# Gate and up products interleaved with attention units in an attention and gated feed-forward kernel on eight cores

## What was changed

The second stage now also makes the queries, keys and values of all heads and stores them to DRAM (qscr, kscr, vscr); attention loads a head at a time. Attention's units are interleaved with whole 32-matmul tiles of the gate and up products (16 for G, 16 for U, 512 rows each), spread by product_time, 176 such pairs over 640 units; their hidden values go to DRAM (hscr). Scores have two buffers in place of three, gate and up one bank each; the lag is four units in place of six. Silu there is built from a Tanh. The last stage keeps down and output projection, eight row tiles to a weight load in place of four, with weights cast as they are loaded and not from a bfloat16 copy.

```diff
-LAG = 6
-NP, NPT, NS = 5, 7, 3
+LAG = 4
+NP, NPT = 4, 6
...
-    d16 = dt("d16", [4 * 128, NIC * 512], BF16, "Internal")
-    wo16 = dt("wo16", [4 * 128, NH * 512], BF16, "Internal")
+    qscr = dt("qscr", [NH * 128, OWN], BF16, "Internal")
+    kscr = dt("kscr", [NH * 128, S], BF16, "Internal")
+    vscr = dt("vscr", [NH * 128, 32 * VS], BF16, "Internal")
+    hscr = dt("hscr", [2 * 128, NIC * 1024], BF16, "Internal")
...
-                        W = wup[h % 2]
+                    W = wup[h % 2]
+                    g.wait_ge(wup_in[h % 2], 16 * (h // 2 + 1))
+                    for k, (kind, cc) in enumerate(PIECES):
+                        m = h * NPC + k
+                        copied(g, m - 3)
                         for z in range(2):
...
+            def product_time(n):
+                _, i, s_, ns, _ = UNITS[n]
+                w = width(i, s_, ns)
+                return 4 * w + 2 * (w // 128) * 129 + (256 if s_ == ns - 1 else 0)
+
+            def steps():
+                total = sum(product_time(n) for n in range(NU))
+                lead = 4 * product_time(0)
+                ev, done, halves = [], 0, 0
+                for n in range(NU + LAG):
+                    if n < NU:
+                        ev.append(("S", n))
+                        done += product_time(n)
+                    if n >= LAG:
+                        m = n - LAG
+                        ev += [("PV", m), ("merge", m)]
...
+                    due = 2 * NGU * max(0, done - lead) // (total - lead) if n < NU + LAG - 1 else 2 * NGU
+                    if n >= NU - 1:
+                        due = 2 * NGU - (NU + LAG - 1 - n)
+                    due += due % 2
+                    while halves < due:
+                        ev.append(("G" if halves % 2 == 0 else "U", halves // 2))
+                        halves += 1
+                return ev
...
+                            t = u // 2
+                            g.wait_ge(h_set, u + 1)
+                            e.dma_start(out=hscr[(hf // 2) * 128:(hf // 2 + 1) * 128, i * 1024:(i + 1) * 1024],
+                                        in_=hst[t % 3][:]).then_inc(h_out[t % 3], 16)
...
+                            g.wait_ge(hd_in[h % 2], 80 * (h // 2 + 1))
+                            g.wait_ge(pads_set, min(h, 1) + 1)
+                        if n >= 2:
+                            g.wait_ge(act_done, EXP[n - 2])
+                        P = r3(ps_s[n % 2][:], 2)
...
+                        u = ev_[1]
+                        i, hf = u // 4, u % 4
+                        if ev_[0] == "G":
+                            g.wait_ge(gu_in[i % 2], 32 * (i // 2 + 1))
+                            g.wait_ge(xc_in[hf], 16)
+                            g.wait_ge(tg_set, u)
+                            bk, W = ps_g, gw[i % 2]
+                        else:
+                            g.wait_ge(h_set, u)
+                            bk, W = ps_u, uw[i % 2]
+                        for dc in range(NDC):
+                            mm = e.matmul(bk[:], W[:, dc * 128:(dc + 1) * 128], xc[hf][:, dc * 512:(dc + 1) * 512],
+                                          start=(dc == 0), stop=(dc == NDC - 1))
+                        mm.then_inc(gu_mm, 1)
                 g.wait_ge(pv_done, NU)
+                g.wait_ge(gu_mm, 2 * NGU)
                 e.nop().then_inc(stage_done, 1)
...
+                        u = ev_[1]
+                        i, t = u // 4, u // 2
+                        g.wait_ge(th_set, u + 1)
+                        g.wait_ge(h_set, u)
+                        e.scalar_tensor_tensor(tg[:], th[u % 2][:], 1.0, ps_g[:], ALU.add, ALU.mult).then_inc(tg_set, 1)
+                        if u % 2 == 0:
+                            g.wait_ge(h_out[t % 3], 16 * (t // 3))
+                        g.wait_ge(tg_set, u + 1)
+                        e.scalar_tensor_tensor(hst[t % 3][:, (u % 2) * 512:(u % 2 + 1) * 512], ps_u[:], gu[:, i:i + 1],
+                                               tg[:], ALU.mult, ALU.mult)._wait_ge(gu_mm, 2 * u + 2).then_inc(h_set, 1)
                 g.wait_ge(merged, NU)
                 g.wait_ge(inv_set, NH * NB)
...
-                        e.activation(dst, src, AF.Copy)._wait_ge(
-                            piece_done, h * NPC + k + 1).then_inc(act_done, 1)
+                    elif ev_[0] == "G":
+                        u = ev_[1]
+                        g.wait_ge(tg_set, u - 1)
+                        e.activation(th[u % 2][:], ps_g[:], AF.Tanh, scale=gh[:, u // 4:u // 4 + 1])._wait_ge(
+                            gu_mm, 2 * u + 1).then_inc(th_set, 1)
                 g.wait_ge(act_done, n_act)
...
+                                    in_=hscr[g2 * 128:(g2 + 1) * 128, j * 4096:(j + 1) * 4096]).then_inc(hd2_in[j], 16)
...
+                    e.dma_start(out=wo[:, z * 2048:(z + 1) * 2048],
+                                in_=wo_d[db * 128:(db + 1) * 128, z * 2048:(z + 1) * 2048]).then_inc(wo_in, 16)
+
...
-                                    if hh == NH - 1:
-                                        mm.then_inc(w_mm, 1)
+                for b_ in range(8):
+                    g2 = b_ // 4
+                    for ic in range(NIC):
+                        q = b_ * 11 + ic // 4
+                        if ic % 4 == 0:
+                            g.wait_ge(dw_in[q % 4], 16 * (q // 4 + 1))
+                            g.wait_ge(hd2_in[ic // 4], 16 * (g2 + 1))
+                        for tt in range(8):
+                            if ic == 0:
+                                g.wait_ge(r_set, 8 * (b_ - 1) + tt + 1)
+                            mm = e.matmul(bk[tt][:], hdn[:, ic * 1024 + tt * 128:ic * 1024 + (tt + 1) * 128],
+                                          dw[q % 4][:, (ic % 4) * 512:(ic % 4 + 1) * 512],
+                                          start=(ic == 0), stop=(ic == NIC - 1))
+                            if ic == NIC - 1:
+                                mm.then_inc(d_mm, 1)
...
+                    g.wait_ge(wo_in, 64 * (b_ + 1))
+                    for tt in range(8):
+                        g.wait_ge(oc_in[tt // 4], 16 * (g2 + 1))
+                        g.wait_ge(y_set, 8 * b_ + tt + 1)
+                        for hh in range(NH):
+                            mm = e.matmul(bk[tt][:], oc[tt // 4][:, hh * 512 + (tt % 4) * 128:hh * 512 + (tt % 4 + 1) * 128],
+                                          wo[:, hh * 512:(hh + 1) * 512], start=(hh == 0), stop=(hh == NH - 1))
+                        mm.then_inc(w_mm, 1)
```

More of the change, by code:

```diff
@@ L539, in a_scalar, with head_tiles @@
                 e.nop().then_inc(stage_done, 1)
[L541 to L546, removed]
+        cctx = gctx.enter_context(ExitStack())
+        sbc = lambda n, sh, d: cctx.enter_context(nc.sbuf_tensor(n, sh, d))
+        kk, vv, qn, qp = [None] * 2, [None] * 2, [None] * 2, [None] * 2
+        gw, uw = [None] * 2, [None] * 2
+        def head_tiles(i):
+            kk[i] = sbc(f"kk{i}", [128, S], BF16)
+            vv[i] = sbc(f"vv{i}", [128, 32 * VS], BF16)
+            qn[i] = sbc(f"qn{i}", [128, OWN], BF16)
+            qp[i] = sbc(f"qp{i}", [128, OWN], BF16)
+            gw[i] = sbc(f"gw{i}", [128, D], BF16)
+            uw[i] = sbc(f"uw{i}", [128, D], BF16)
+        head_tiles(0)
+        pads_set, hd_in, gu_in = sem("pads_set"), sems("hd_in", 2), sems("gu_in", 2)
         with ExitStack() as ctx:
@@ new lines, in build @@
+            qst = [sb(f"qst{z}", [128, 512], BF16) for z in range(2)]
+            stg = [sb(f"stg{k}", [128, 1024], BF16) for k in range(6)]
+            stv = [sb(f"stv{k}", [128, 8 * VS], BF16) for k in range(4)]
+            ps_r = [ps(f"ps_r{i}", [128, 512], F32) for i in range(2)]
+            ps_p = [ps(f"ps_p{i}", [128, 1024], F32) for i in range(3)]
+            csq_in, wqr_in, qp_out = sem("r_csq_in"), sems("r_wqr_in", 4), sems("r_qp_out", 2)
+            kv_in, wup_in, st_out = sems("r_kv_in", 8), sems("r_wup_in", 2), sems("r_st_out", 10)
@@ new lines, in landing, with load_head @@
+            def landing(m):
+                k = m % NPC
+                src = ps_p[m % 3]
+                if k < 6:
+                    return stg[k][:], src[:]
+                return r3(stv[k - 6][:], 8)[:, :, 0:128], r3(src[:], 8)
+            def load_head(e, h):
+                rows = slice(h * 128, (h + 1) * 128)
+                i = h % 2
+                e.dma_start(out=qn[i][:], in_=qscr[rows, :]).then_inc(hd_in[i], 16)
+                for z in range(2):
+                    row = ((h // 4) * 2 + z) * 128 + 32 * (h % 4)
+                    e.dma_start(out=qp[i][z * 32:(z + 1) * 32, :], in_=qpscr[row:row + 32, :]).then_inc(hd_in[i], 16)
+                e.dma_start(out=kk[i][:], in_=kscr[rows, :]).then_inc(hd_in[i], 16)
+                e.dma_start(out=vv[i][:], in_=vscr[rows, :]).then_inc(hd_in[i], 16)
@@ L582, in r_gp @@
-                for u in range(16):
+                e.memset(qp[0][64:128, :], 0.0).then_inc(pads_set, 1)
```

(246 more changed lines are left out.)

548 lines of the change are left out of this document (136 added, 412 removed).

## What the kernel has to compute

```python
xn = layernorm(x)                                  # x: 4 x 4096 x 2048
q_c = rms_norm(xn @ wq_down.T)                     # rank 1536
q_nope, q_pe = q_c @ wq_up.T, rope(q_c @ wq_rope.T)   # 16 heads, 128 + 64
kv_c = rms_norm(xn @ wkv_down.T)                   # rank 512
k_nope, v = split(kv_c @ wkv_up.T)                 # 16 heads, 128 + 128
k_rope = rope(xn @ wk_rope.T)                      # 64, shared by the heads
s = softmax(causal(q @ k.T * scale)) @ v           # float32 softmax
s = s.reshape(...) @ wo.T
h = silu((xn @ gate_w.T) * gate_s) * ((xn @ up_w.T) * up_s)   # 5632 wide
g = silu((h @ down_w.T) * down_s)
out = x + s * g
```

## The kernel as it stood

| What | Value |
|---|---|
| Time, median of 3 (lowest) | 4277.33 us (4274.8) |
| Profiled execution | 4243.12 us, span 4241.6 us |
| Granted clock of the cores | 0.962 to 0.967 |
| PE, DVE, ACT, POOL busy | 87%, 35%, 28%, 13% |
| PE busy from 0 to 470 us | 271.33 us |
| PE busy from 900 to 1400 us | 433.20 us |
| PE busy from 2300 to 2450 us | 148.32 us |
| First and last rotary product (L606) | 588.3 and 672.4 us |
| First up-projection piece | 680.24 us |
| Wait for the first gate and up tiles, begins | 2071.98 us |
| PE waits for gate and up tiles, 678 to 2200 us | 37.7 us, of which one of 33.7 |
| Elementwise product of the gated unit (L1116), one | 751 ns |
| Load of an activation table on ACT, one | 1283 ns |

### Its profile

The page is one execution under the profiler, slowest core; times in us unless marked ns, Lnnn a source line. Parts: engine busy times, 40 slices in busy tenths (PEclk is TensorE's granted clock), DMA queues, the critical chain, the costliest instruction groups (busy, mean ns, idle before and its releaser), DMA issues.

```text
span 4241.6 us, 60554 instructions; the slowest of 8 cores (4190.5 to 4241.6 us)
## 1 busy us (share of the span) xinstructions
PE 3700.4 (87%) x22128; PEld 1890.2 (45%) x22128; DVE 1479.6 (35%) x3106; ACT 1188.0 (28%) x1591; POOL 536.3 (13%) x743
## 2 busy tenths in 40 slices
PE   0787678878889888888599999997999999999898
PEld 0333334555555555555344444443444444444343
DVE  1444434767777777678401111000001111100000
ACT  1222203656666666567301000000000101000000
POOL 0221122111111111111111111000000000000001
PEclk9898889999999999999899999998999999999999
DMA  9544453887888888877887787865554444436554
GB/s 187 133 116 126 123 135 64 127 111 127 128 136 130 128 126 142 117 130 131 172 126 118 125 135 122 183 192 203 180 179 110 75 75 80 76 79 190 184 185 141
DMA packets 783216, 566.77 MB, mean 134 GB/s; under 512 B 689744, under 2 KB 698192, under 8 KB 773072
## 3 DMA queue, kind: packets, MB, share of 16 engines
q1 hardware_dynamic: 711840, 318.04, 36.6%
q0 software_dynamic: 42288, 171.46, 23.1%
q10 hardware_dynamic: 28800, 73.41, 5.8%
HBM read 499.34 MB, written 73.40 MB: 135 GB/s over the span
## 4 chain that ended last, share of the span: by engine, by line
PE 64%; DVE 14%; DMA 13%; issue 5%; ACT 3%; SPq 1%; POOL 0%; DVEq 0%; ACTq 0%; POOLq 0%
PE bk L1065 26%; PE bk L1080 13%; DVE nmx L888 9%; PE bk L1098 5%; PE ps_s L821 4%; DMA pt<-pp 3%; PE ps_mm L361 3%; DMA dw<-d 2%; DMA xt<-xn 2%; PE ps_kv L361 2%; DMA uw<-upP 2%; PE ps_r L606 2%; PE ps_s L851 2%; PE ps_s L854 2%; PE ps_s L833 2%
## 5 line engine op out<-in xcount | busy, mean ns | idle before, releaser
L927 ACT ACTIVATE pp<-ps_s,bia,scq 128x1024 bf16<-128x1024 f32 (+3 forms) x640 | 686.2, 1075 | 363.6 <-DVE bia L891 161.9
L888 DVE TENSOR_REDUCE nmx<-ps_s 128x1 f32<-128x1024 f32 (+3 forms) x640 | 676.5, 1057 | 310.8 <-PE ps_s L854 195.9
L1065 PE MATMUL bk<-xc,gw 128*128 128x512 bf16 x2816 | 645.2, 383 | 49.6 <-DMA uw<-upP 46.2
L1080 PE MATMUL bk<-dw,hdn 128*128 128x512 bf16 x2816 | 619.0, 382 | 47.0 <-DMA dw<-d 45.5
L1065 PE MATMUL bk<-xc,uw 128*128 128x512 bf16 x2816 | 636.5, 379 | 0.0
L1116 DVE SCALAR_TENSOR_TENSOR hdn<-bk,us_s,sg 128x512 bf16<-128x512 f32 x176 | 131.9, 751 | 1143.1 <-PE bk L1065 1060.1
L1065 PEld LDWEIGHTS bk<-xc,gw 128*128 128x128 bf16 x2816 | 276.8, 99 | 390.8 <-issue 66.0
L1080 PEld LDWEIGHTS bk<-dw,hdn 128*128 128x128 bf16 x2816 | 276.2, 98 | 387.9 <-issue 63.3
L1151 ACT ACTIVATE sg<-bk,gs_s 128x512 f32<-128x512 f32 x176 | 120.8, 687 | 1111.2 <-PE bk L1065 1065.5
L1065 PEld LDWEIGHTS bk<-xc,uw 128*128 128x128 bf16 x2816 | 275.5, 98 | 332.3
L871 PE MATMUL ps_o<-vv,pt 128*128 128x129 bf16 x4352 | 358.8, 221 | 72.0 <-DMA pt<-pp 67.4
(11 more groups left out here) (100 smaller groups left out, 2734.6 us busy)
## 6 DMA issues: line engine op xcount, KB each, us to landing
dw<-d SPq DMA_DIRECT2D x176, 512.0 KB, 4.8
gw<-gateP POOLq DMA_DIRECT2D x88, 512.0 KB, 6.4
uw<-upP POOLq DMA_DIRECT2D x88, 512.0 KB, 9.0
xb<-xk ACTq DMA_DIRECT2D x32, 1024.0 KB, 6.0
wo_s<-wo SPq DMA_DIRECT2D x16, 2048.0 KB, 9.0
d<-downP POOLq DMA_DIRECT2D x44, 512.0 KB, 12.2
xo<-xk ACTq DMA_DIRECT2D x64, 256.0 KB, 4.5
out<-xo ACTq DMA_DIRECT2D x64, 256.0 KB, 5.9
```

Source lines behind the costliest of these rows:

```text
L888: e.tensor_reduce(nmx[n % 8][:], r3(buf(e_)[:], 2)[:, :, 0:w], AX.XY, ALU.max, negate=True)._wait_ge(sc_done, n + 1).then_inc(max_set, 1)
L927: e.activation(r3(pp[n % NP][:, 0:2 * w], 2), r3(buf(e_)[:], 2)[:, :, 0:w], AF.Exp, bias=bia[n % 8][:], scale=scq[:, i:i + 1])._wait_ge(bi ...
L1065: mm = e.matmul(bk[pr * 2 + z][:], W[u_i % 2][:, dc * 128:(dc + 1) * 128], xc[hf][:, dc * 512:(dc + 1) * 512], start=(dc == 0), stop=(dc = ...
L1080: mm = e.matmul(bk[tt][:], hdn[:, ic * 1024 + hf * 512 + tt * 128: ic * 1024 + hf * 512 + (tt + 1) * 128], dw[q % 3][:, (ic % 4) * 512:(ic ...
```

## Timing with the edit

The kernel now needs 2.3% more time.

The changed kernel takes 4372.26 us (median; lowest 4356.18) against 4276.07 us measured beside it: ratio 1.0226, 95% interval 1.0174 to 1.0278. It is slower by about 96 us. All traces are read on core 3, where the span goes from 4241.6 to 4344.3 us, +102.7, and where the first stage is unchanged: the first rotary product is at 588.4 us before and 588.2 after.

What follows compares the result with a forecast made beforehand. TensorE, busy 87% of the span, was taken to bound the kernel. About 170 us of its idle time would go and some 220 come, net 10 to 50 us slower: 4295 us, 8 times in 10 between 4150 and 4420.

Steps and rivals of the forecast that it cites:

- The likeliest class: Whole kernel: a time within 2% of the kernel before, chance 0.53.
- some uncertainty about catching up: Attention: unsized deduction from some 220 us of new idle time, as VectorE and ScalarE catch up during a pair.
- The term for the bursts: Attention between pairs: with two score buffers the third unit waits for the first, about 1 us x 176 = 176 us.
- The transposes: Attention: product pairs hide some of 67.4 us of transpose waits, the shorter lag gives some back; 20 us off.
- the load of four x tiles: In front of the first gate and up pairs: this load adds 15 us.
- the start of gate and up: Wait for the first gate and up tiles, 37.7 us with what follows it, goes: say 50 us off.
- The 20 us for the first hidden values: Start of the last stage: loading hidden values adds 20 us.
- the second stage's 10 us: Second stage: its start and drain cost about 10 us more.
- The old waits for score buffers: Attention: 61.0 us before the units' scores and about 40 us more before the pieces go.
- The rival of table loads: Attention's ScalarE: Tanh and Exp load tables twice per pair, giving about 4520 us; slower by over 2% had chance 0.25.

## Looking back

### Why the prediction came close and sized the loss too small

The forecast was 4295 us, slower by about 19, with a range of 4150 to 4420; measured were 4372 us, slower by 96. The direction and the range held. The likeliest class, within 2%, is neither met nor missed for certain: the ratio is 1.0226, its interval 1.0174 to 1.0278. The forecast's own terms, 171 us of idle time gone and 221 come, give 50 us more and so 4327 us; for the step from there to 4295 it names only "some uncertainty about catching up", without a figure. The sum came near the measured 96 us partly by luck, since its errors are as large as the result: on core 3 the score buffers cost 56 us more than forecast and the transposes with the load of the x tiles 55 more, while the other waits came out 38 us better (123 us more of waits in all, where the span grew by 103).

**The main cause.** Attention's scores have two PSUM buffers in place of three, and a pair of gate and up tiles comes only after every 3.6 units. Within such a burst TensorE outruns the maximum and the exponential, and waits for a buffer to be emptied: 233.2 us on core 3, against 102.1 us before. That is the greatest part of the loss. With the tiles one at a time, a deletion of one line, the wait fell to 23.5 us, the core's span from 4344.3 to 4116.5 us, and the kernel took 4134.25 us beside 4247.01 us of the kernel before. It is the two together that cost. The kernel before, with its third buffer taken away and nothing else changed, took 4656.77 us and waited 408 us for buffers on core 3; two buffers with mostly one or two units between single tiles cost 23.5 us.

**The term for the bursts was too small.** The forecast had about 1.0 us for each of the 176 pairs of tiles, 176 us; measured were 233.2 us, 1.3 a pair. The step that failed was to count one stall to a burst, the third unit's wait for the first one's exponential (a chain of 3.8 us less 2.64 us of TensorE's work on two units, less for narrow units), with only "a little more" for bursts of four. The third units' waits were sized well: 185.9 us. What was missing are the fourth units': 105 of the 177 bursts have four, and their fourth units waited 68 times, 45.5 us in all. In one such burst the third unit waited 1.40 us, and the fourth 0.86 us more, since it needs the second one's exponential, and VectorE comes to the second maximum only after the first unit's maximum, bias and a merge. Nor did it matter there that the third unit is a narrow one, since its wait is for the wide first one.

**The transposes had the wrong sign.** The forecast took off 20 us for them, and put 15 us on for the load of four x tiles; the waits rose by 50, from 67.4 to 117.5 us. It had overlooked what the new loads do to the transposes in the same 16 DMA engines. A head is now loaded at one event, 2.8 MB, and gate and up weights, 1 MB, come every 50 us or so. A transpose issued near neither took 3.1 us (median), near the weights' load 8.1, near a head's 7.6, near both 15.8, and 59.9 us of the 117.5 are waits for transposes near both. With the head's load in 11 parts the waits fell by 35.5 us (about 31 of them away from the stage's start, whose loads stayed as they were). The stage's start, with 8 MB of x tiles, the first weights and the first head's load in front of the first transposes, holds one wait of 29.9 us. How much the lag of four in place of six adds was not separated: a lag of three made the waits 385.1 us, one of six was not tried. The Trainium skill ("DMA: Bandwidth & Descriptors", section "Queues, rings and completion order") says that each DMA engine goes round-robin between the queues that have work, packet by packet. The long landings beside a load on another queue agree with a shared engine; no run here shows the turns themselves.

**What was gained was right, even a little more.** The forecast took off about 50 us for the start of gate and up; the waits for gate and up weights, 46.2 us before, are gone on core 3. The waits for the down weights, which the forecast had not named, fell from 45.5 to 1.7 us. The 20 us for the first hidden values came out as 25.1, and the second stage's 10 us as one wait group of 7.0. The old waits for score buffers were foreseen to go, and came back as the term above.

**The rival of table loads did not happen.** Tanh and Exp alternate 176 times, which by the forecast's rival would have cost 1.28 us each time and led to 4520 us, but core 3's whole trace of the changed kernel has four table loads, one in the third stage. The Trainium skill ("ScalarE: Activation LUTs", section "Table sets: the hidden batching unit") lists tanh in the set of exp; the trace agrees.

### What to carry to other kernels

When work that needs one engine is interleaved with work that runs through a chain of engines, the size of the grain matters as much as the balance: count how many units follow each other before the next filler, and compare their time on TensorE with the chain's, serial engines included, at the number of buffers there is. If filler needs PSUM banks that were buffers, use finer filler. Spread large loads, too, when small transfers on the critical path share the DMA engines, and look for places where two of them are issued together; moving the weights' load away from the head's was not tried here. The lag between a transfer's issue and its use has to cover the transfer as it is beside such loads, not its median.

### What the runs showed of the hardware

**Stalls also cost clock.** In the changed kernel TensorE on core 3 stood idle for 8.65 us before 1879.46 us, waiting for a transpose. The granted clock fell to the lower of its two levels, 1.2 in place of 2.4 GHz, within that wait, and was back to the higher at 1885 us, when TensorE had worked again from 1879.46 us on (us; busy times; clock, DMA share, GB/s):

```profile
1870.00:1875.00 5.00, 0.82 (x8) 0.49 (x5) 1.56 (x3) 0.00 (x0) 0.00 (x0) 0.99 1.03 331
1875.00:1885.00 10.00, 5.54 (x29) 3.37 (x30) 2.21 (x5) 1.98 (x2) 0.00 (x0) 0.50 0.78 218
1886.00:1900.00 14.00, 12.16 (x82) 6.65 (x81) 7.94 (x19) 5.41 (x9) 1.74 (x3) 1.00 0.60 124
```

Two score products took 0.85 us there in the chain, against 0.43 elsewhere:

```profile
1880.49 0.85 PE ps_s L958 x2
```

With a lag of three the third stage's mean clock was 0.92, against 0.97, and its matmuls were busy 2135.41 us in place of 2049.32: 86 us beside the waits. Some 12 of them are the draining at 73 more stops, by the estimate of 0.16 us a stop; the rest goes with the lower clock.

**Transposes beside bulk loads.** A DMA transpose issued on SyncE's queue takes 3.1 us in the median with no bulk load near, and 8.1 us beside 1 MB of weights that GpSimd issues (90 transposes on core 3). Beside those weights and a head's 2.8 MB it takes 15.8 us (16 transposes, those at the stage's start left out).
